# Square in the other product bank, a new order on VectorE, and one matmul for the x sizes of a chunk

## The edit

Square of a stage is written into the upper half of the `ps_rk` bank that the next stage's product uses, where it was beside tanh in `ps_act`; for stages 0 to 2 it waits until the seed of the next stage is in that bank. The low part of tanh waits for the high part alone. On VectorE the low part moves ahead of `sum_b` in stage 0 and of `end_b` in stage 3, `split_h_lo` moves behind the update of q in stage 2, and `size_x` moves behind the cube. The four size columns of a chunk go through one matmul of four columns, after the first 32 matmuls of stage 1's product, where four matmuls of one column were summed ahead of that product; a new reduction on VectorE (`bound_x`) takes the largest of the four, ahead of the update of q in stage 1.

```diff
--- before.py
+++ after.py
@@ -86,6 +86,7 @@
 
         ones = sb("ones", [P, P], BF16)
         x_sizes = sb("x_sizes", [P, T], BF16)
+        x_bound = sb("x_bound", [P, T // CHUNK])
         x_pow2 = sb("x_pow2", [P, T // CHUNK])
         x_scale = sb("x_scale", [P, T // CHUNK])
         gi_unscale = sb("gi_unscale", [P, T // CHUNK])
@@ -147,10 +148,10 @@
 
         ps_act = bank("ps_act")
         ps_own = bank("ps_own")
-        th, sq = ps_act[:, 0:KB], ps_act[:, KB:2 * KB]
+        th = ps_act[:, 0:KB]
         y_b, part = ps_own[:, 0:KB], ps_own[:, KB:2 * KB]
 
-        size_sums = ps_rk[1][:, 300:300 + T // CHUNK + 1]
+        size_sums = ps_rk[1][:, 300:300 + CHUNK + 1]
 
         half_rz = [ps_rz[:, 0:KB], ps_rz[:, KB:2 * KB]]
         start_places = [ps_rk[0][:, 0:KB], ps_rk[1][:, 0:KB], ps_gi[0][:, 0:KB], ps_gi[1][:, 0:KB]] + half_rz + [ps_n[:, 0:KB]]
@@ -189,6 +190,7 @@
         x_size_ready = sem("x_size_ready")
         wih_size_ready = sem("wih_size_ready")
         size_summed = sem("size_summed")
+        x_bound_ready = sem("x_bound_ready")
         x_scaling = sem("x_scaling")
         wih_scaling = sem("wih_scaling")
         gi_summed = sem("gi_summed")
@@ -253,6 +255,16 @@
         def x_rounds(u):
             return 16 * ((u - SLOTS) // X_SLOTS + 1)
 
+        def sq_place(t, s):
+
+            return ps_act[:, KB:2 * KB] if t == 0 and s == 0 else ps_rk[(s + 1) % 2][:, KB:2 * KB]
+
+        def sums_place(c):
+
+            if c < 2:
+                return (size_sums[:, 0:CHUNK], ps_own[:, 0:CHUNK])[c]
+            return ps_act[:, KB:KB + CHUNK]
+
         def sums_of(c):
 
             return c + 1 if c == 0 else c + 2
@@ -358,12 +370,13 @@
                     pe.wait_ge(e1_seeded, t + 1)
                 else:
                     pe.wait_ge(e_seeded, 3 * t + s)
+                pe.wait_ge(th_hi_ready, 4 * t + s + 1)
+
+                def before_lo():
+                    pe.wait_ge(th_lo_ready, 4 * t + s + 1)
                     if s == 1 and sizes_chunk(t) is not None:
-                        c = sizes_chunk(t)
-                        sum_x_sizes(c, size_sums[:, c:c + 1])
-                pe.wait_ge(th_hi_ready, 4 * t + s + 1)
-                product(ps_rk[s % 2], K, cpl_hi, cpl_lo, 0, th_hi, th_lo, rk_summed,
-                        before_lo=lambda: pe.wait_ge(th_lo_ready, 4 * t + s + 1))
+                        sum_x_sizes(sizes_chunk(t))
+                product(ps_rk[s % 2], K, cpl_hi, cpl_lo, 0, th_hi, th_lo, rk_summed, before_lo=before_lo)
 
             def gates_rz(u, first=0, end=None):
                 if first == 0:
@@ -377,15 +390,10 @@
                 pe.wait_ge(h_lo_ready, u + 1)
                 product(ps_n, K, whh_hi, whh_lo, 8 * P, h_hi, h_lo, n_summed)
 
-            def sum_over_partitions(sums, sizes, count):
-                for i in range(count):
-                    mm = nc.tensor.matmul(sums, ones[:, :], sizes[:, i:i + 1], start=False, stop=(i == count - 1),
-                                          skip_group_check=True)
-                mm.then_inc(size_summed, 1)
-
-            def sum_x_sizes(c, sums):
+            def sum_x_sizes(c):
                 pe.wait_ge(x_size_ready, CHUNK * (c + 1))
-                sum_over_partitions(sums, x_sizes[:, CHUNK * c:CHUNK * (c + 1)], CHUNK)
+                nc.tensor.matmul(sums_place(c), ones[:, :], x_sizes[:, CHUNK * c:CHUNK * (c + 1)], start=(c > 1), stop=True,
+                                 skip_group_check=True).then_inc(size_summed, 1)
 
             def project(first, lo, hi):
                 for n in range(lo, hi):
@@ -416,8 +424,8 @@
             pe.wait_ge(zeros_ready, 1)
             keep_busy(ps_rz[:, :], zeros, 1)
             pe.wait_ge(ones_ready, 3)
-            sum_x_sizes(0, size_sums[:, 0:1])
-            wih_sum = size_sums[:, T // CHUNK:T // CHUNK + 1]
+            sum_x_sizes(0)
+            wih_sum = size_sums[:, CHUNK:CHUNK + 1]
             for k in range(K):
                 pe.wait_ge(wih_size_ready, k + 1)
                 mm = nc.tensor.matmul(wih_sum, ones[:, :], wih_sizes[:, k:k + 1], start=False, stop=(k == K - 1),
@@ -481,7 +489,7 @@
             second_round(9)
             pe.wait_ge(gi_ready, 2)
             second_round(10)
-            sum_x_sizes(1, ps_own[:, 0:1])
+            sum_x_sizes(1)
             pe.wait_ge(gi_ready, 6)
             second_round(11)
 
@@ -638,7 +646,9 @@
 
             def square(t, s):
 
-                nc.scalar.activation(sq, q[:, s, :], ACT.Square,
+                if s < 3 and (t, s) != (0, 0):
+                    act.wait_ge(e_seeded, 3 * t + s + 1)
+                nc.scalar.activation(sq_place(t, s), q[:, s, :], ACT.Square,
                                      scale=(STAGE_DT[s] / 3) ** 0.5).then_inc(sq_ready, 1)
 
             def split_whh_hi(k):
@@ -793,7 +803,8 @@
             def split_tanh_lo(t, s):
 
                 dve.wait_ge(th_hi_ready, 4 * t + s + 1)
-                dve.wait_ge(sq_ready, 4 * t + s + 1)
+                if (t, s) == (0, 0):
+                    dve.wait_ge(sq_ready, 1)
                 fma(th_lo[:, :], th, TANH_SCALE, th_hi[:, :], th_lo_ready, ALU.subtract)
 
             def stage_cube(t, s):
@@ -802,7 +813,7 @@
                 if s == 1:
 
                     dve.wait_ge(n_in_ready, min(t + 2, T))
-                nc.vector.scalar_tensor_tensor(out=cube[:, :] if s == 0 else part, in0=sq, scalar=-OWN[s], in1=q[:, s, :],
+                nc.vector.scalar_tensor_tensor(out=cube[:, :] if s == 0 else part, in0=sq_place(t, s), scalar=-OWN[s], in1=q[:, s, :],
                                                op0=ALU.add, op1=ALU.mult).then_inc(cube_ready, 1)
 
 
@@ -815,12 +826,15 @@
                     src = xs_raw[:, x_slot(u), :]
                 largest(x_sizes[:, u:u + 1], src, x_size_ready)
 
+            def bound_x(c):
+                dve.wait_ge(size_summed, sums_of(c))
+                nc.vector.tensor_reduce(x_bound[:, c:c + 1], sums_place(c), AX.X, ALU.max).then_inc(x_bound_ready, 1)
+
             def scale_x(c, i):
                 power = x_pow2[:, c:c + 1]
-                sums = ps_own[:, 0:1] if c == 1 else size_sums[:, c:c + 1]
                 if i == 0:
-                    dve.wait_ge(size_summed, sums_of(c))
-                    nc.vector.tensor_scalar(power, sums, 2.0 ** -60, 2.0 ** -14, op0=ALU.max,
+                    dve.wait_ge(x_bound_ready, c + 1)
+                    nc.vector.tensor_scalar(power, x_bound[:, c:c + 1], 2.0 ** -60, 2.0 ** -14, op0=ALU.max,
                                             op1=ALU.mult).then_inc(x_scaling, 1)
                 elif i == 1:
                     dve.wait_ge(x_scaling, 4 * c + 1)
@@ -859,13 +873,14 @@
             nc.vector.memset(zeros, 0.0).then_inc(zeros_ready, 1)
             nc.vector.memset(ones[:, :], 1.0).then_inc(ones_ready, 1)
             nc.vector.memset(size_sums, 0.0).then_inc(ones_ready, 1)
-            nc.vector.memset(ps_own[:, 0:1], 0.0).then_inc(ones_ready, 1)
+            nc.vector.memset(ps_own[:, 0:CHUNK], 0.0).then_inc(ones_ready, 1)
             nc.vector.memset(half[:, :], 0.5).then_inc(half_ready, 1)
             dve.wait_ge(cond_loaded, 16)
             largest(mags[:, MAG_COND:MAG_COND + 1], q[:, 0, :], max_steps)
             nc.vector.tensor_scalar(b_state[:, :], q[:, 0, :], BETA, -ALPHA, op0=ALU.mult, op1=ALU.add).then_inc(consts_ready, 1)
             for u in range(CHUNK):
                 size_x(u)
+            bound_x(0)
             for i in range(3):
                 scale_x(0, i)
 
@@ -908,7 +923,7 @@
             size_wih(2)
             size_wih(3)
             dve.wait_ge(size_summed, 2)
-            nc.vector.tensor_scalar(wih_pow2[:, :], size_sums[:, T // CHUNK:T // CHUNK + 1], 2.0 ** -60, 2.0 ** -14, op0=ALU.max,
+            nc.vector.tensor_scalar(wih_pow2[:, :], size_sums[:, CHUNK:CHUNK + 1], 2.0 ** -60, 2.0 ** -14, op0=ALU.max,
                                     op1=ALU.mult).then_inc(wih_scaling, 1)
             dve.wait_ge(wih_scaling, 1)
             nc.vector.tensor_scalar(wih_pow2[:, :].bitcast(I32), wih_pow2[:, :].bitcast(I32), 0x7F800000, None,
@@ -961,6 +976,7 @@
             split_whh_lo(1)
             store_first(8)
             split_whh_lo(2)
+            bound_x(1)
             for i in range(4):
                 scale_x(1, i)
             split_whh_lo(3)
@@ -1090,10 +1106,11 @@
                 if t > 0:
                     stage_y(t, 0)
                 seed_e(t, 1)
+                if t > 0:
+                    split_tanh_lo(t, 0)
                 if more_cells:
                     sum_b(t, 0)
                 if t > 0:
-                    split_tanh_lo(t, 0)
                     stage_cube(t, 0)
 
                 if more_cells and t > 0:
@@ -1118,12 +1135,14 @@
                     sum_b(t, 1)
                 stage_base(t, 1)
                 stage_b(t, 1)
+                c = sizes_chunk(t)
+                if c is not None:
```

(26 more changed lines are left out.)

## The computation

```python
def cell(h, x):                      # GRU, 64 steps
    gi = x @ W_ih + b_ih
    gh = h @ W_hh + b_hh
    r = sigmoid(i_r + h_r); z = sigmoid(i_z + h_z)
    n = tanh(i_n + r * h_n)
    h_new = (1.0 - z) * n + z * h

def _derivative(q, p, drive, coupling, bias):     # four times in each of 64 steps
    i_couple = tanh(q) @ coupling.T
    dq = q - q ** 3 / 3.0 - p + drive + i_couple + bias
    dp = EPSILON * (q + ALPHA - BETA * p)

x = x + gru(cond, x)
x = x + rk4(cond, cond, x)           # q and p clipped to +-20 after each step
```

## The kernel as it stood

| what | value |
|---|---|
| median of 3 runs | 939.99 us (939.63 to 940.57) |
| the profiled execution: its time | 939.98 us |
| its span | 938.2 us |
| PE busy | 905.3 us (96%) |
| DVE (VectorE) busy | 884.7 us (94%) |
| ACT (ScalarE) busy | 681.1 us (73%) |
| POOL (GpSimd) busy | 363.1 us (39%) |
| granted TensorE clock, mean | 0.999 |
| chain that ended last | PE 88%, DVE 7%, issue 2%, ACT 2%, DMA 1% |

### One profiled run, no edit

The page is one execution under the profiler, slowest core; times in us unless marked ns, Lnnn a source line. Parts: engine busy times, 40 slices in busy tenths (PEclk is TensorE's granted clock), DMA queues, the critical chain, the costliest instruction groups (busy, mean ns, idle before and its releaser), DMA issues.

```text
span 938.2 us, 55624 instructions
## 1 busy us (share of the span) xinstructions
PE 905.3 (96%) x23959; PEld 863.2 (92%) x23959; DVE 884.7 (94%) x2372; ACT 681.1 (73%) x1669; POOL 363.1 (39%) x504
## 2 busy tenths in 40 slices
PE   5899999999999999999999999999999999999787
PEld 2689999999999999999999999999999999999774
DVE  7989999999999999999999999999999999999997
ACT  4958777777777777777777777777777777766653
POOL 0014444434434444443443444344344444433331
PEclk9999999999999999999999999999999999999999
DMA  9201111111011011101101110111000000000000
GB/s 341 75 25 32 43 32 33 31 37 33 26 38 32 28 37 32 37 26 38 32 26 37 32 35 29 37 32 31 21 21 26 27 15 26 27 20 20 26 15 14
DMA packets 29333, 35.83 MB, mean 38 GB/s; under 512 B 3616, under 2 KB 27936, under 8 KB 28960
## 3 DMA queue, kind: packets, MB, share of 16 engines
q1 hardware_dynamic: 29088, 32.27, 10.6%
HBM read 23.87 MB, written 8.39 MB: 34 GB/s over the span
## 4 chain that ended last, share of the span: by engine, by line
PE 88%; DVE 7%; issue 2%; ACT 2%; DMA 1%; SPq 0%; DVEq 0%; ACTq 0%
PE ps_rk L350 36%; PE ps_gi L404 25%; PE ps_rz L350 18%; PE ps_n L350 9%; DVE wih_lo L759 1%; DMA gi<-wih_in 1%; DVE q L759 1%; PE ps_gi L413 1%; DVE ps_own L805 1%; ACT ps_act L633 0%; ACT th_hi L637 0%; DVE ps_own L762 0%; DVE whh_lo L759 0%; DVE ps_own L759 0%; ACT gi L576 0%
## 5 line engine op out<-in xcount | busy, mean ns | idle before, releaser
L633 ACT ACTIVATE ps_act<-q 128x256 f32<-128x256 f32 x256 | 98.9, 386 | 157.4 <-DVE q L759 156.1
L404 PE MATMUL ps_gi<-xs_hi,wih_hi 128*128 128x256 f16 x720 | 196.3, 273 | 0.3 <-ACT gi L576 0.3
L404 PE MATMUL ps_gi<-xs_hi,wih_lo 128*128 128x256 f16 x720 | 196.2, 273 | 0.0
L404 PE MATMUL ps_gi<-xs_lo,wih_hi 128*128 128x256 f16 x720 | 196.2, 273 | 0.0
L350 PE MATMUL ps_rk<-th_hi,cpl_lo 128*128 128x64 f16 x4096 | 161.3, 193 | 13.7 <-ACT th_hi L637 12.8
L350 PEld LDWEIGHTS ps_rk<-th_hi,cpl_lo 128*128 128x128 f16 x4096 | 144.0, 98 | 20.2 <-issue 16.7
L350 PE MATMUL ps_rk<-th_lo,cpl_hi 128*128 128x64 f16 x4096 | 161.4, 193 | 0.0
L350 PE MATMUL ps_rk<-th_hi,cpl_hi 128*128 128x64 f16 x4096 | 161.4, 193 | 0.0
L350 PEld LDWEIGHTS ps_rk<-th_hi,cpl_hi 128*128 128x128 f16 x4096 | 137.1, 98 | 0.0
L350 PEld LDWEIGHTS ps_rk<-th_lo,cpl_hi 128*128 128x128 f16 x4096 | 137.1, 98 | 0.0
L759 DVE SCALAR_TENSOR_TENSOR th_lo<-ps_act,th_hi 128x256 f16<-128x256 f32 x256 | 108.1, 422 | 23.3 <-ACT ps_act L641 22.9
(11 more groups left out here) (175 smaller groups left out, 2070.5 us busy)
## 6 DMA issues: line engine op xcount, KB each, us to landing
ring<-x_in SPq DMA_DIRECT2D x64, 128.0 KB, 2.3
out<-ring SPq DMA_DIRECT2D x64, 128.0 KB, 1.9
xs_raw<-x_in SPq DMA_DIRECT2D x60, 128.0 KB, 2.2
gi<-wih_in SPq DMA_DIRECT2D x4, 768.0 KB, 8.3
whh_raw<-whh_in SPq DMA_DIRECT2D x4, 768.0 KB, 11.5
cpl_raw<-cpl_in SPq DMA_DIRECT2D x1, 1024.0 KB, 15.6
q<-cond_in SPq DMA_DIRECT2D x1, 128.0 KB, 2.1
h<-cond_in SPq DMA_DIRECT2D x1, 128.0 KB, 8.6
```

The lines of the kernel that those rows point to most:

```text
L404: last = nc.tensor.matmul(ps.rearrange("p (j b) -> p j b", j=CHUNK), w[:, k, m * P:(m + 1) * P], v[:, :, k, :], start=(r == 0), stop=(r == ...
L633: nc.scalar.activation(th, q[:, s, :], ACT.Tanh).then_inc(th_ready, 1)
```

## A guess before measuring

The prediction took TensorE to bound the steady part and summed 939.99 - 1.0 (size matmuls) - 1.1 (low tanh near the end) + 0.6 (chunk steps) + 0.3 (start-up reductions) = 938.8 us, range 936.8 to 941.6 us.

## Measured

The kernel now needs 0.86% more time.

The changed kernel took 948.07 us (median of 6 runs, 947.29 to 950.56), the kernel before 940.17 us in the same comparison (6 runs, 939.63 to 940.86). The ratio is 1.0086, 95% interval 1.0073 to 1.0099: slower by 7.9 us, where 1.2 us faster was forecast. The profiled execution took 948.49 us, its span is 946.7 us.

A forecast was written before the change was run, and what follows sets the result against it.

The forecast's parts named there:

- TensorE bounds the steady part, busy 100.00 of 100 us: Steady part, 500 to 600 us: TensorE busy all 100.00 us, VectorE 96.19, ScalarE 75.37; TensorE idles only in start-up and near the end.
- Square moves by about 0.5 us and the cube behind it by 0.15; 0.04 us lost in each of 14 chunk steps: Chunk steps: Square's wait for the seed plus a 0.15 us reduction delay q about 0.3 us; 0.6 us charged in all.
- One matmul for four saves 0.07 us in 14 products, 1.0 us: Coupling products: four size matmuls occupy TensorE 0.10 us, one should take a quarter; 1.0 us saved in all.
- 0.3 us for two reductions in the start-up: Start-up: two more reductions on VectorE, estimated at 0.15 us each, cost 0.3 us.
- 1.1 us gained near the end: Near the end: low tanh's wait for Square sums to 4.3 us; a quarter, 1.1 us, counted as gained.
- The strongest way to slower: Some 59 full steps: Square's delay pushes gates, cube, q; VectorE loses 0.08 us a step beyond slack, 943.5 us; slower chance 0.20.

## Review

### Why the prediction was wrong

The forecast was 938.8 us, a gain of 1.2; measured were 948.07 us, a loss of 7.9 us. **The main cause: the change lengthened VectorE's own round of a step, its length less the waits for TensorE, from 13.41 to 13.79 us, past TensorE's 13.73, so that VectorE set the pace of steps 3 to 49.** An ordinary step lost 0.06 us; a chunk step (one in four, the one that works out a chunk's scale) lost 0.29, and the step behind it 0.11. Two parts share the cause. Square's wait for the seed takes the round to 13.61 us (0.58 us of new waits less 0.37 given back by the low part of tanh). The new order of VectorE's instructions takes it on to 13.79 (0.43 us of new waits less 0.25 that q_sum no longer loses to GpSimd). Taking away either is enough for an ordinary step: with the order alone undone the kernel took 943.61 us, and with Square of stages 0 to 2 in SBUF and without its wait 942.01 us, where the kernel before took 939.4 and 939.7 us; both had ordinary steps of 13.73 us.

Step by step:

- *TensorE bounds the steady part, busy 100.00 of 100 us.* Right of the kernel before, and misleading: VectorE was 0.32 us a step behind it as second. The room was read off at one place, high tanh of stage 2 ready 0.34 us before TensorE began on it, and that place was judged by itself. Two things are wrong with it. TensorE takes 0.12 us from high tanh even when it stands idle for it, so 0.22 us were slack; after the change they were gone, and TensorE waited 0.04 us there in a chunk step, as charged. And this was not the place where the time was lost: VectorE's delays add up over the four stages, and TensorE waited at the product of the next step's stage 0, 0.06 us in an ordinary step and 0.38 us right after a chunk step. The step fails there: slack has to be taken round the whole loop of the second engine.
- *Square moves by about 0.5 us and the cube behind it by 0.15; 0.04 us lost in each of 14 chunk steps.* Square waited 0.45 us. The delay came out three times a step, at the gate's product and at two cubes, 0.58 us in all; freeing the low part of tanh gave back 0.37 of it, as it came 0.41 us behind the seed in stage 2 where it had come 0.72 behind it. The loss was charged to chunk steps alone, 0.6 us for 14 of them; in the trace steps 3 to 58 lose 5.6 us, 0.06 in an ordinary step and 0.29 in a chunk step.
- *The order was given no price.* This is the term that was missing. Moving `split_h_lo` away put an instruction right behind the one it reads (0.53 us in place of 0.33), and moving `end_b` and `size_x` away left VectorE at the low part of tanh of stage 3 too early by 0.23 us. With the x size alone put back ahead of it the kernel took 944.79 us and its ordinary steps 13.73. With Square as it was, where the low part of tanh waits for it, the new order made the kernel 971.50 us, with steps of 14.26: the order is dearer still with the old Square, and the new Square does not need the order.
- *One matmul for four saves 0.07 us in 14 products, 1.0 us.* The product was held up by 0.03 us in place of 0.10, so the size is right. It was worth nothing: the update of q behind that product had waited 0.09 us for TensorE, and the new reduction ahead of it takes 0.09 us of VectorE; from there to the end of the chunk step VectorE waited for TensorE nowhere. The kernel before with the sums alone measured 939.84 against 939.38 us, ratio 1.0001.
- *0.3 us for two reductions in the start-up.* With the sums alone the first clip of q came at 69.53 us, before at 69.75: no cost. In the changed kernel it came at 70.84, and with no more than the x size put back ahead of the low part of tanh, at 69.19; over all the kernels it lay between 69.2 and 71.1. So the 1.1 us there can't be put down to the change.
- *1.1 us gained near the end.* The last five steps lost 0.5 us (13.69 for 13.50 us a step, then 12.59 for 12.77). With Square in SBUF and without its wait, steps 59 to 61 took 13.36 us, 0.14 less than before: a gain was there to be had, and the wait took it and more.
- *The strongest way to slower* was named: VectorE losing more than the slack in every full step, 943.5 us at 0.08 us a step. It is half of what happened: Square's delay alone left ordinary steps at 13.73 us, and the order's waits, which it does not have, took them to 13.79. Its price was also too low for chunk steps, 0.29 us. Slower by over 0.2% had been given a chance of 0.20.

What stays open: chunk steps are shown less well. They took 13.89 us before, 14.00 with Square and the sums, 14.01 with the order and no wait, 14.17 with the x size back and 14.18 in the changed kernel. Laid out like the ordinary step, the 0.29 us are these. Square's wait costs 0.59 us and gives 0.41 back: 0.18. The order costs 0.12 us, as the update of q stands close behind the base that it reads, and wins nothing from GpSimd, since q_sum loses 0.25 us less to it but the product of two one-column scales (`gi_unscale`) 0.28 more: 0.15. VectorE's waits for TensorE are used up, the reduction in their place counted: -0.15. The other 0.11 us lie in differences of 0.01 to 0.03. `gi_unscale` now starts 0.17 us behind the start of a GpSimd addition and ends with it; before, it stood 0.28 us ahead of the end of a GpSimd instruction. Before and after (timeline of VectorE):

```profile
535.55 0.29 DVE L834 TENSOR_TENSOR gi_unscale<-x_pow,wih_pow 128x1 f32<-128x1 f32 x1
...
541.20 0.57 DVE L848 TENSOR_TENSOR gi_unscale<-x_pow,wih_pow 128x1 f32<-128x1 f32 x1
541.70 0.41 DVE L769 SCALAR_TENSOR_TENSOR th_lo<-ps_act,th_hi 128x256 f16<-128x256 f32 x1
```

With `gi_unscale` ahead of it, the low part of tanh is not reached too early in a chunk step. So the x size put back had no wait to fill there, and chunk steps stayed at 14.17. No run moves `gi_unscale` alone, so its share is read and not shown. Nor were the 1.3 us of steps 1 and 2 taken apart, nor which of `split_h_lo` and `end_b` costs how much.

With the order undone, and with the x size put back, the profiled executions also show step 59 at 15.23 us, where the changed kernel has 13.69. TensorE was granted 0.83 and 0.85 of its clock from 880 to 890 us, with 0.50, the lower of its two levels, through 2 us of them (882 to 884 us, and 880 to 882), after it had been busy for 6.44 of the 10 us before 880. Up to 1.5 us of what those two kernels stay behind may thus not be the change's. The mean clocks of their executions speak for most having had it: 0.997 or 0.998 in nine of eleven and 0.999 in the fastest of each (941.53 and 943.69 us), where the changed kernel had 1.000 in five of six.

### What to carry to other kernels

When one engine is busy 100% and the next 96%, work out the second one's own round: the length of its cycle less the waits for the first. The difference is all that a delay or a new order may cost, and it is spent once, by all parts of a change together. A distance from "ready" to "taken up" is slack only beyond what it is where the engine stands and waits. In an in-order queue an instruction that "can move" may be what covers a dependence or a wait behind it; before it is moved, look at the distance between its two neighbours once they touch.

### What the runs showed of the hardware

An instruction of VectorE that read two operands in SBUF was held up by GpSimd. The cube with both inputs in SBUF took 0.42 us alone, 0.58 when GpSimd's instruction had 0.30 us to go and 0.75 when it had 0.46: its end came 0.28 to 0.29 us after that of GpSimd's instruction. With one of the two, Square, in PSUM it took 0.42 to 0.43 us whatever GpSimd did. The Trainium skill, page "SBUF — State Buffer", section "SBUF: two separate sides", calls the port pair of the two "an exclusive lock", held for a whole instruction. This case's traces agree: the end goes by when the other's instruction ends, and not by a share of bandwidth. The same is seen in the kernel before, where q_sum took 0.66 us and ended 0.28 us after a GpSimd addition; after the change it starts 0.17 us ahead of that addition and takes 0.42.

A dependence between neighbours on VectorE can cost 0.20 us: the update of q starts 0.53 us behind the base that it reads, where another instruction starts 0.33 us behind it. Not every pair costs as much: the seed starts 0.46 us behind the y that it reads.

TensorE's first weight load came 0.11 to 0.12 us after high tanh was ready where TensorE stood idle for it.

Busy time hides such waits. VectorE's busy share fell from 96.19 to 94.66% while it became what the kernel waits for; TensorE's stayed at 99.77%.
